# A gated cross-attention and feed-forward block: keys and values copied out unscaled, output row factors from sums of squares

**Profiler page.** The page is one execution under the profiler, slowest core; times in us unless marked ns, Lnnn a source line. Parts: engine busy times, 40 slices in busy tenths (PEclk is TensorE's granted clock), DMA queues, the critical chain, the costliest instruction groups (busy, mean ns, idle before and its releaser), DMA issues.

```text
span 1878.1 us, 26505 instructions
## 1 busy us (share of the span) xinstructions
PE 1817.4 (97%) x10824; PEld 1055.3 (56%) x10824; DVE 1269.2 (68%) x1838; ACT 734.2 (39%) x1082; POOL 249.8 (13%) x262
## 2 busy tenths in 40 slices
PE   6888999999999999999999999999999999999999
PEld 5733445444544454444445847748568486584774
DVE  6876666788687877785754775757658667476562
ACT  6443443323333333322222734526336254263450
POOL 0011110112011211211892000000000000000000
PEclk9989999999999999999999999999999999999999
DMA  9349892577347743875117034061340521603401
GB/s 366 96 114 211 196 230 57 118 170 188 94 120 179 177 104 93 217 177 138 57 34 179 1 86 128 23 146 47 84 130 2 128 85 38 177 1 89 126 1 45
DMA packets 308011, 218.42 MB, mean 116 GB/s; under 512 B 254001, under 2 KB 267441, under 8 KB 307890
## 3 DMA queue, kind: packets, MB, share of 16 engines
q1 hardware_dynamic: 276624, 165.72, 34.7%
q10 hardware_dynamic: 31266, 51.02, 10.1%
HBM read 116.54 MB, written 38.80 MB: 83 GB/s over the span
## 4 chain that ended last, share of the span: by engine, by line
PE 70%; DVE 11%; DMA 10%; ACT 4%; issue 3%; SPq 1%; ACTq 1%; POOL 1%; DVEq 0%; POOLq 0%
PE psT L1493 16%; PE psS L1418 9%; PE psD L1418 7%; PE psS L1507 7%; PE psD L1507 7%; PE psS L1493 7%; PE psT L1507 6%; DMA breg<-in_wffn 4%; PE psS L1524 4%; DVE stats L885 2%; PE psT L1401 2%; PE psD L1540 2%; DMA breg<-xn 2%; DMA x_scratch<-xreg 2%; DVE breg L1112 1%
## 5 line engine op out<-in xcount | busy, mean ns | idle before, releaser
L1418 PE MATMUL psS<-areg,breg 128*128 128x512 f16 x1536 | 342.6, 381 | 12.7 <-DMA breg<-xn 12.3
L1418 PE MATMUL psD<-areg,xreg 128*128 128x512 f16 x1488 | 331.4, 380 | 13.5 <-DVE xreg L1005 5.6
L1493 PE MATMUL psT<-wreg 128*128 128x256 f16 x2800 | 311.4, 273 | 0.0
L1493 PEld LDWEIGHTS psT<-wreg 128*128 128x128 fp8e4 x2800 | 274.0, 98 | 33.1
L1418 PEld LDWEIGHTS psS<-areg,breg 128*128 128x128 f16 x1536 | 150.1, 98 | 197.4 <-DMA breg<-xn 16.5
L1418 PEld LDWEIGHTS psD<-areg,xreg 128*128 128x128 f16 x1488 | 144.5, 98 | 189.1 <-issue 13.9
L505 POOL TENSOR_TENSOR rstd<-var,nhalf 128x1 f32<-128x1 f32 x96 | 59.7, 622 | 1396.3 <-DVE var L895 1389.4
L1258 DVE TENSOR_TENSOR areg<-breg,areg 128x512 f16<-128x512 f32 x160 | 108.5, 687 | 39.3 <-ACT areg L809 38.4
L1493 PE MATMUL psS<-wreg 128*128 128x256 f16 x1120 | 128.0, 273 | 0.0
L692 ACT ACTIVATE breg<-breg,cst 128x512 f16<-128x512 f32 x80 | 57.7, 722 | 158.6 <-DMA breg<-in_wffn 121.8
L1493 PEld LDWEIGHTS psS<-wreg 128*128 128x128 fp8e4 x1120 | 109.6, 98 | 12.7
(11 more groups left out here) (209 smaller groups left out, 2593.4 us busy)
## 6 DMA issues: line engine op xcount, KB each, us to landing
breg<-in_wffn ACTq DMA_DIRECT2D x40, 512.0 KB, 4.6
breg<-in_wffn ACTq DMA_DIRECT2D x80, 256.0 KB, 3.5
xreg<-in_x SPq DMA_DIRECT2D x32, 512.0 KB, 4.1
x_scratch<-xreg SPq DMA_DIRECT2D x32, 512.0 KB, 2.6
xreg<-x_scratch SPq DMA_DIRECT2D x32, 512.0 KB, 5.9
out<-xreg SPq DMA_DIRECT2D x32, 512.0 KB, 3.0
xn<-x_scratch SPq DMA_DIRECT2D x14, 512.0 KB, 3.8
breg<-x_scratch SPq DMA_DIRECT2D x14, 512.0 KB, 4.6
```

What stands on the lines that cost most here:

```text
L1418: last = nc.tensor.matmul(half(ps, h), left[:, cols], half(right[:, c, :], h), start=first, stop=final)
L1493: last = nc.tensor.matmul(bank[ps][:, c * HTOK:(c + 1) * HTOK], fc_chunks[i][:, d, k * P:(k + 1) * P], x2T[i][:, part * HD2 + d, :], start ...
```

**Old kernel.**

| | before |
| --- | --- |
| median of 3 runs | 1877.69 us (1875.5 to 1880.65) |
| the profiled execution: time, span | 1879.94 us, 1878.1 us |
| TensorE matmul busy in the span | 1817.4 us (97%) |
| VectorE busy | 1269.2 us (68%) |
| ScalarE busy | 734.2 us (39%) |
| TensorE busy from 0 to 45 us, 45 to 84 us | 30.92 us, 29.80 us |
| TensorE busy from 100 to 112 us, 112 to 130 us | 7.47 us, 16.33 us |
| granted clock, 84 to 90, 90 to 100, 112 to 130 us | 0.76, 1.00, 0.75 |

**Reference program.**

```python
x = x + tanh(g_xattn) * xattn(layernorm(x), ctx, mask, Wq, bq, Wk, bk, Wv, bv, Wo, bo, gamma, beta, rs)
x = x + tanh(g_ffn) * ffn(layernorm(x), w_fc, w_proj)
# x 4 x 1024 x 1024, ctx 4 x 64 x 1024, 16 heads of 64
# xattn: q = hs @ Wq.T + bq; k = ctx @ Wk.T + bk; v = ctx @ Wv.T + bv
#   scores = clip(q k^T / 8, -50, 50), masked keys to -50; probs = softmax(scores)
#   delta = rs * ((probs v) @ Wo.T + bo); return (delta - mean) / sqrt(var + eps) * gamma + beta
# ffn: square(relu(x @ T(w_fc).T)) @ T(w_proj).T, T makes weights ternary: -m, 0 or m
```

**Change tried.** The loads stay in their order. Keys and values are copied out of PSUM with the plain bias (`rows_out`), the keys inside the loop over Wq's chunks, and multiplied by their row factor in place later (`rows_scaled`). Wo's row factors no longer come from VectorE's maximum of each row: ScalarE squares and sums each row (`wo_squares`), and VectorE makes the factors of four rows' chunks at a time, from the exponent of half the sum's (`output_gains`). The splits of Wo (`weight_hi`, `weight_lo`) move from before the score preparation to between its chunks, and behind it. TensorE waits for them chunk by chunk.

```diff
-            def rows_out(n, dst, mm, copied):
-
-                act.wait_ge(bkp_ready, n + 1)
+            def rows_out(dst, bias, mm, copied):
                 for j in range(PAIRS):
                     act.wait_ge(mm, j + 1)
-                    nc.scalar.activation(dst[:, j, :], bank[j][:, 0:NB * S2], ACT.Identity,
-                                         scale=rowp[:, n * PAIRS + j:n * PAIRS + j + 1],
-                                         bias=bkp[:, n * PAIRS + j:n * PAIRS + j + 1]).then_inc(copied, 1)
+                    nc.scalar.activation(dst[:, j, :], bank[j][:, 0:NB * S2], ACT.Identity, bias=bias[:, j:j + 1]
+                                         ).then_inc(copied, 1)
+
+            def rows_scaled(n, dst, copied):
+
+                act.wait_ge(copied, PAIRS)
+                act.wait_ge(row_gain, (n + 1) * PAIRS)
+                for j in range(PAIRS):
+                    nc.scalar.activation(dst[:, j, :], dst[:, j, :], ACT.Copy,
+                                         scale=rowp[:, n * PAIRS + j:n * PAIRS + j + 1]).then_inc(rows_done, 1)
+
+            def wo_squares(chunks):
+                for c in chunks:
+                    act.wait_ge(wo_loaded[c], 16)
+                    nc.scalar.activation(areg[:, 4 * c * KB:4 * (c + 1) * KB], f32_chunk(woT_f32, c), ACT.Square,
+                                         accum_out=norms[:, c:c + 1]).then_inc(wo_squared, 1)
...
                     weight_hi(0, c - 1, wq_f32, wq_hi)
+                if c == 5:
+                    rows_out(kT, bk_c, k_mm, k_copied)
...
-            rows_out(0, kT, k_mm, k_copied)
+            rows_scaled(0, kT, k_copied)
             x_hi_part(0)
-            for c in range(PAIRS):
+            wo_squares(range(6))
+            rows_out(vT, bv_c, v_mm, v_copied)
+            wo_squares(range(6, PAIRS))
+            act.wait_ge(wo_squared, PAIRS)
+            for c in range(DC):
+                prep_hi(0, a_hi, psA[0], a_mm, a_hi_done, [c])
+                if c % 2:
+                    weight_hi(1, c // 2, woT_f32, woT_hi)
+                if c == 3:
+                    rows_scaled(1, vT, v_copied)
+            for c in range(4, PAIRS):
                 weight_hi(1, c, woT_f32, woT_hi)
...
-            def scaled_bias(n, bias):
-
-                dve.wait_ge(row_gain, (n + 1) * PAIRS)
-                nc.vector.tensor_tensor(bkp[:, n * PAIRS:(n + 1) * PAIRS], bias, rowp[:, n * PAIRS:(n + 1) * PAIRS],
-                                        ALU.mult).then_inc(bkp_ready, 1)
+            def output_gains(cols):
+
+                p, g = rowp[:, PAIRS + cols.start:PAIRS + cols.stop], rowg[:, PAIRS + cols.start:PAIRS + cols.stop]
+                dve.wait_ge(wo_squared, cols.stop)
+                link(nc.vector.tensor_scalar(p, norms[:, cols], TINY ** 2, None, ALU.max))
+                link(nc.vector.tensor_scalar(p.bitcast(i32), p.bitcast(i32), 0x7F800000, None, ALU.bitwise_and))
+                link(nc.vector.tensor_scalar(p.bitcast(i32), p.bitcast(i32), 0.5, float(127 << 22), ALU.mult, ALU.add))
+                link(nc.vector.tensor_scalar(p.bitcast(i32), p.bitcast(i32), 0x7F800000, None, ALU.bitwise_and))
+                link(nc.vector.reciprocal(g, p))
+                nc.vector.tensor_scalar(g, g, WTOP, None, ALU.mult).then_inc(row_gain, cols.stop - cols.start)
...
-            scaled_bias(0, bk_c)
             ln1_part(0)
             xn_part(0, first=True)
             weight_lo(0, PAIRS - 1, wq_f32, wq_hi, wq_lo)
-            dve.wait_ge(k_copied, PAIRS)
+            dve.wait_ge(rows_done, PAIRS)
             magnitude(column(MAX_K), kT, AX.XY, max_k)
 
-            def output_chunks(chunks):
-                for c in chunks:
-                    dve.wait_ge(wo_loaded[c], 16)
-                    weight_gain(1, c, woT_f32)
-                    if c:
-                        weight_lo(1, c - 1, woT_f32, woT_hi, woT_lo)
-
-            output_chunks(range(1))
             x_lo_part(0)
             dve.wait_ge(maxall_k, 1)
             link(nc.vector.tensor_copy(p2[:, 0:1], mxall[:, MAX_K:MAX_K + 1]))
             link(gains(slice(0, 1)))
             link(nc.vector.tensor_scalar(s_scale, p2[:, 0:1], 1.0 / (WTOP ** 2 * XS * HD ** 0.5), None, ALU.mult))
             block_diagonal(0, 0, kT, gain[:, 0:1], kbd_ready)
-            output_chunks(range(1, PAIRS))
-            scaled_bias(1, bv_c)
-            weight_lo(1, PAIRS - 1, woT_f32, woT_hi, woT_lo)
+            output_gains(slice(0, 4))
             ln1_part(1)
             link(nc.vector.reciprocal(s_inv, s_scale))
             link(nc.vector.tensor_scalar(clip_lo, s_inv, -CLIP, None, ALU.mult))
             key_clip(0)
-            for c in range(2):
+            output_gains(slice(4, PAIRS))
+            for c in range(DC):
+                if c == 6:
+                    dve.wait_ge(rows_done, 2 * PAIRS)
+                    magnitude(column(MAX_V), vT, AX.XY, max_v)
                 prep_lo(0, c, a_hi, a_lo, psA[0], a_hi_done, a_lo_done)
-            dve.wait_ge(v_copied, PAIRS)
-            magnitude(column(MAX_V), vT, AX.XY, max_v)
-            for c in range(2, DC):
-                prep_lo(0, c, a_hi, a_lo, psA[0], a_hi_done, a_lo_done)
+                if c % 2:
+                    weight_lo(1, c // 2, woT_f32, woT_hi, woT_lo)
+            for c in range(4, PAIRS):
+                weight_lo(1, c, woT_f32, woT_hi, woT_lo)
             xn_part(1)
...
-            pe.wait_ge(split_lo, 2 * PAIRS)
             for c in range(PAIRS):
+                pe.wait_ge(split_lo, PAIRS + c + 1)
                 prep_value_chunk(0, c, psV[0],
```

More of the change, by code:

```diff
@@ L204, in flamingo_block @@
         rowg = sb("rowg", [P, 2 * PAIRS], fp32)
-        bkp = sb("bkp", [P, 2 * PAIRS], fp32)
+        norms = sb("norms", [P, PAIRS], fp32)
         MAX_K, MAX_V, MAX_BO = range(3)
@@ L249, in flamingo_block @@
         max_k, max_v, maxall_k, maxall_v = (sem(n) for n in ("max_k", "max_v", "maxall_k", "maxall_v"))
-        row_gain, bkp_ready = sem("row_gain"), sem("bkp_ready")
+        row_gain, wo_squared = sem("row_gain"), sem("wo_squared")
+        rows_done = sem("rows_done")
         gain_v_ready = sem("gain_v_ready")
@@ L255, in flamingo_block @@
         bd_hi_done, kbd_ready, vbd_ready = sem("bd_hi_done"), sem("kbd_ready"), sem("vbd_ready")
-        mask_flag, clip_ready = sem("mask_flag"), sem("clip_ready")
+        clip_ready = sem("clip_ready")
         a_mm, a_hi_done, a_lo_done = sem("a_mm"), sem("a_hi_done"), sem("a_lo_done")
@@ L736, in _ @@
             weight_hi(0, PAIRS - 1, wq_f32, wq_hi)
-            rows_out(0, kT, k_mm, k_copied)
+            rows_scaled(0, kT, k_copied)
             x_hi_part(0)
-            for c in range(PAIRS):
+            wo_squares(range(6))
[9 more added lines that the diff above has]
+            for c in range(4, PAIRS):
                 weight_hi(1, c, woT_f32, woT_hi)
-            rows_out(1, vT, v_mm, v_copied)
-            prep_hi(0, a_hi, psA[0], a_mm, a_hi_done, range(DC))
             x_hi_part(1)
@@ L949, in weight_lo @@
                                                in1=hi[:, c, :], op0=ALU.mult, op1=ALU.subtract).then_inc(split_lo, 1)
-            def scaled_bias(n, bias):
-                dve.wait_ge(row_gain, (n + 1) * PAIRS)
-                nc.vector.tensor_tensor(bkp[:, n * PAIRS:(n + 1) * PAIRS], bias, rowp[:, n * PAIRS:(n + 1) * PAIRS],
-                                        ALU.mult).then_inc(bkp_ready, 1)
+            def output_gains(cols):
[7 more added lines that the diff above has]
+                nc.vector.tensor_scalar(g, g, WTOP, None, ALU.mult).then_inc(row_gain, cols.stop - cols.start)
             def key_clip(b):
                 nc.vector.tensor_scalar(clip_hi[:, :], mask[:, ds(b * S2, S2)], 0.5, 2 * CLIP, ALU.is_gt, ALU.mult
-                                        ).then_inc(mask_flag, 1)
-                dve.wait_ge(mask_flag, b + 1)
+                                        ).then_inc(clip_ready, 1)
+                dve.wait_ge(clip_ready, 2 * b + 1)
                 nc.vector.tensor_scalar(clip_hi[:, :], clip_hi[:, :], CLIP, s_inv, ALU.subtract, ALU.mult
                                         ).then_inc(clip_ready, 1)
-                dve.wait_ge(clip_ready, b + 1)
+                dve.wait_ge(clip_ready, 2 * b + 2)
             def prep_lo(b, c, hi, lo, ps, hi_done, done):
```

**Effect.** Change in run time: -0.53%.

| | before | after |
| --- | --- | --- |
| median of 20 runs each | 1875.42 us (1865.21 to 1883.6) | 1864.85 us (1852.52 to 1875.13) |
| ratio after to before, 95% interval | | 0.9947 (0.9927 to 0.9966) |
| span of the profiled execution | 1878.1 us | 1868.8 us |

The ratio is a gain of 9.9 us of 1875.42 (6.4 to 13.7). It is faster by more than 0.3%. Single runs of either kernel lie up to 23 us apart, so the gain is read from the 20 runs and from fixed points of the traces, not from one span against another.

A forecast was written before the change was run, and what follows sets the result against it. TensorE was taken as the limit after about 112 us; before that, VectorE done near 93 instead of 99.57 us and the old chain to the clip start the value preparation some 7 us earlier, lasting to 1870.7 us, range 1865.5 to 1876.0.

The forecast's parts named there:

- Both waits of TensorE for its banks go away, and the score preparation starts near 66 us: Around the value projection, unscaled copies remove TensorE waits of 7.77 and 8.95 us; score preparation starts 18 us earlier.
- The unscaled copies are what brings the gain in: At TensorE's value projection, copies without factors take both waits away; score preparation starts 18 us earlier, not all arriving.
- VectorE is through with its splits near 93 us instead of 99.57: VectorE's queue from 68 us, with splits between score chunks, is done near 93 us, where before it was 99.57.
- This count of passes in one queue: VectorE from 68 us: 8 x 1.15 + 8 x 1.2, value maximum 2.4, waits of about 4 us for ScalarE.
- The clip ends near 105 us, and the value preparation starts some 7 us earlier: After the splits, rstd wait of 1.68 us and 12 us through the clip, ending near 105 instead of 111.7 us.
- Those 7 us last to the end: From the value preparation on TensorE is dense, so its start some 7 us earlier lasts to the kernel's end.
- the longer idle time: TensorE idles longer ahead of the value preparation, although that starts some 7 us earlier.
- The range: Whole kernel's time: 1865.5 to 1876.0 us around 1870.7 us.
- The other side: GpSimd's reduction or ScalarE's order stalls VectorE until about 106 us; clip 6 us late, near 1884 us; slower 0.06.

**Why the prediction was right in its direction and too small in its size.**

The value preparation is the stage in which TensorE folds Wo with the values; it starts once VectorE has clipped the first tile's scores, and the score preparation, which folds Wq with the keys, comes before it.

**The main cause of the gain** is that VectorE no longer finds the maxima of Wo's eight row chunks. A chunk took it 1.9 us (a maximum of 1.22 us and four small steps), 15 us in all, in a queue that had to be through before the first clip and so before the value preparation. Some 7 of these 15 us arrive at the end of that queue: making the factors from the squares takes VectorE 2.4 us, it waits 2.4 us longer for ScalarE and GpSimd (6.7 us for 4.3 from its maximum over the keys to its last split), and the early key copies, which stand ahead of Wq's last chunks on ScalarE, start that maximum 3.1 us later. With the factors from squares alone put into the kernel before, that kernel took 0.9973 and 0.9958 of its time in two timings (the second 0.9936 to 0.9981); with the early unscaled copies alone 0.9999 (0.9981 to 1.0016); with both 0.9947 (0.9927 to 0.9966). Whether the early copies add something once the maxima are gone (the ratios differ by 0.0015 and 0.0026, with intervals that overlap) stays open.

- *Both waits of TensorE for its banks go away, and the score preparation starts near 66 us.* Right: 66.32 us, and 0.77 us of waiting left out of 16.7.
- *The unscaled copies are what brings the gain in: they start the score preparation 18 us earlier, and what is left of that is the gain.* The step that failed. The prediction never named the maxima as the thing won. With the copies alone TensorE started at 66.04 us and then waited 7.46 us for a bank that VectorE had not drained, and the time did not change. The idle stretches had moved and not vanished: 0.8, 7.5 and, ahead of the value preparation, 12.7 us, 20.9 in all, where the kernel before has 7.8, 9.0 and 4.5 us, 21.2 in all.
- *VectorE is through with its splits near 93 us instead of 99.57.* Right: 92.57 us, by two small misses that cancel: the score splits began at 69.42 us and not at 68, and of some 4 us of waiting for ScalarE behind that 1.82 came. This count of passes in one queue is what made the rest of the sum hold although the reason was put wrongly.
- *The clip ends near 105 us, and the value preparation starts some 7 us earlier.* Nearly: 104.02 for 111.72 us, 7.7 us: 7.0 from the splits and 0.7 from a shorter wait for GpSimd (0.99 for 1.68).
- *Those 7 us last to the end; 1870.7 us, 1865.5 to 1876.0.* The term of the sum that was too small: measured 9.9 us (6.4 to 13.7), and 1864.85 us lies just under the range. Three things make up the miss of 5.85 us. The base was the median of three runs, 1877.69 us, and 20 runs gave 1875.42: 2.3 us. The lead at the value preparation was 0.7 us larger. The remaining 2.9 us have no cause shown and lie within the interval of the ratio. The clock gave 1.85 us of lead in one profiled execution: TensorE idles longer before the value preparation, and where the stretch at half clock falls into that idle time it costs less (1.5 us against 3.4, measured with extra matmuls that filled the stop in either kernel). That was luck: in the other trace of the changed kernel the lead at the second tile's scores was 8.1 us and not 9.55, and how often the clock falls so well in the 20 runs is not known. The prediction saw the longer idle time and put no price on it, in either direction.
- *The range.* It was too narrow for the spread: single runs of the changed kernel go from 1852.52 to 1875.13 us, and three runs of the kernel before had happened to lie within 5.2 us.
- *The other side: a stall of VectorE until about 106 us.* It did not come: among its splits VectorE waited 1.82 us for ScalarE, and behind them 0.99 us for GpSimd.

The traces show two levels of TensorE's clock, 0.50 and 1.00 of 2.4 GHz (shares between them are means over a change of level). The low stretch lasted to about 107 us in one trace of the changed kernel and to about 112 us in the other. The Trainium skill, page "TensorE: Matmul & The Clock Gate", section "What's actually happening", has the same two levels, 1.2 and 2.4 GHz. It also says that the window in which activity is judged runs freely and does not start anew with a kernel. The two traces of the changed kernel agree. By that rule, one trace's clock stretch is not to be counted as a gain of the change.

**What to carry to other kernels.**

When an engine waits twice for buffers, ask what frees the buffers afterwards: write down the whole queue of the engine that drains them, up to the next point where all must meet, and count its passes. What leaves that queue is the gain, less what the change adds to it or makes it wait for: here 15 us left it and TensorE's next stage began 7.7 us earlier. What only reaches it earlier is not a gain. And take the spread from many runs before a gain of half a per cent is priced: the start of the value preparation differed by 0.4 us between two traces of the changed kernel (104.02 and 103.61) and by 2.4 us between two of the kernel with the squares alone (101.91 and 104.28), while the times of single executions differed by ten and more.

**What the hardware showed that was not expected.**

- GpSimd's reduction over the partitions (one maximum out of 128) is recorded as 0.37 us, but the next instruction in its queue, ready long before, started 7.1 to 8.1 us after the start of that record in every kernel here (92.89 to 100.13 us before, 84.09 to 92.23 after). Ahead of the first reduction, over the keys, stands a similar gap: it started 5.6 to 6.1 us after the end of the instruction before it, and 1.3 to 1.8 us after its input was ready (54.85 to 56.55 us in the changed kernel, where VectorE used the result at 56.97). The second reduction, which follows the first with nothing between them, started 0.1 us after its input. So the gaps stand where GpSimd goes over from ordinary instructions to the reduction, and back; their cause was not tested. In the changed kernel the second gap sets VectorE's wait of 0.99 us ahead of the first clip. The three lines are the changed kernel's.

```profile
56.55 0.38 POOL L519 PARTITION_ALL_REDUCE mxall<-mx  x1 [6.02 <-issue]
84.09 0.37 POOL L519 PARTITION_ALL_REDUCE mxall<-mx  x1 [27.15 <-DVE mx L1049]
92.23 0.79 POOL L506 TENSOR_TENSOR rstd<-var,nhalf 128x1 f32<-128x1 f32 x1 [7.78 <-issue]
```

- The clock stayed at its lower level for 9 us of matmuls without a gap in the kernel before (111.72 to about 121 us), but for 3 us in one trace of the changed kernel (104.02 to about 107) and for about 8.6 us in the other. So in the kernel before the stop of 4.5 us cost 3.4 us more after it was over: with the stop filled by extra matmuls the clock stayed at 1.00, and from the value preparation to the second tile's scores it took 14.53 us instead of 17.91.
